# One fused attention and feed-forward layer: the neighbour product split in two, and the second tile's layer norm moved ahead of the first weight scale

## The chip, the cores and the metric

The program runs on all 8 NeuronCores of one Trainium2 chip. No core talks to another: each works on its own 256 rows (two cores share one of the four sequences and each takes half of it). The metric is the device time of the slowest core, in microseconds (us). The engines are TensorE (PE in the profile), VectorE (DVE), ScalarE (ACT), GpSimd (POOL) and SyncE (SP), whose queue issues the loads and stores.

## What is computed

For each of 4 sequences of 512 rows by 512 values, two graph-attention layers over a context of 512 x 128, and then a feed-forward with quantised weights and activations:

```python
def gat_layer(x, adj, W, a_self, a_neigh, b):
    feat = jnp.einsum('nf,hfo->hno', x, W)
    e = leaky_relu(attn_self[:, :, None] + attn_neigh[:, None, :], 0.2)
    e = e + MASK_VAL * (1.0 - adj)[None, :, :]
    out = jnp.einsum('hnm,hmo->hno', softmax(e), feat) + b[:, None, :]
    return elu(concat_heads(out))
def bitlinear(x, w):   # both operands rounded
    return einsum(act_quant(x), weight_quant(w))    # rows to 8 bit; w to -1, 0, 1 times mean(abs(w))
x = x + gat_layer(gat_layer(ctx, layernorm(x), W0, ...), layernorm(x), W1, ...)
x = x + bitlinear(silu(bitlinear(layernorm(x), W1)), W2)
```

The mask is -1e10 times (1 - layernorm(x)), so each row attends to one neighbour, the column of the largest x. The kernel builds that one-hot selection, follows it twice (the two hops), and proves at the end from norms that the shortcut holds; a general path behind a branch covers the other case and does not run here.

## The kernel before, in words

Everything is written out by hand, one program for each engine, joined by semaphores. The order of the calls in `tensor_program`, `scalar_program`, `vector_program` and `gpsimd_program` is the order in which each engine works; each engine takes its instructions strictly in turn.

1. **Front.** Four tiles of x arrive (128 rows each). For each tile t, DVE finds the largest (`largest(t)`, L963), ACT marks all that are not the largest (`mark_not_top(t)`, L831, tile `not_largest`). PE transposes the two own tiles (`turn_rows`, L682), DVE turns them into `first_hop` (L967), and PE multiplies all four tiles of `not_largest` with it (`join_hops`, L691, 16 matmuls, four for each tile, into four quarter banks). ACT and DVE turn the product into `both_hops`.
2. **Attention.** `select_ctx` (L700), `gat_first` (L707) and `gat_second` (L717, float32, eight matmuls for each own tile, started on `bias_second`, L711, which adds the bias) with an elu behind each. `exp_second(t)` (ACT L881) and `elu_second(t)` (DVE L990) end it.
3. **Layer norm.** For each own tile t, DVE adds the attention (`add_attention`, L994), centres (`centre`, L999), finds the step (L1005, L1006) and rounds (L1009, L1010; before, these four are `round_x`). ACT squares and sums (`square_x2`, L887), POOL makes the reciprocal root (`x_rstd`, L637, L638) and the factor that undoes the quantisation (`x_dequant`, L644).
4. **First weights.** 4 MB arrive in nine loads (`ff_raw`). Each piece is summed in magnitude (`sum_pieces(0, n)`: DVE L978, pieces 0 to 3, 6 and 8; ACT L861, pieces 4, 5 and 7). PE adds the sums over partitions (`weight_total`, L737), DVE makes the scale (`weight_scale`, L1014 to L1018), and then ACT (L868) and DVE (L1023) round four pieces each, and DVE clips four blocks (`clip_block`, L1033). PE needs one clipped block for each quarter of `hidden(t)` (L756), which ACT takes through silu (`silus`, L899).
5. **Second weights and output.** The same for the second matrix, then `turn_h` (L766) of the rounded hidden rows (`round_h`: POOL L650, and for tile 1 half on DVE, L1057), `project` (L778), and `result` (L1063), stored by SP.

`keep_clock(n, ...)` (L677) issues n matmuls on a constant tile whose product nobody reads; they only keep PE busy. PE's clock has two levels, 1.2 and 2.4 GHz, and the profile shows it as a share: 0.50 and 1.00.

## Time and profile before

| | |
|---|---|
| median of 3 runs | 65.52 us (65.46 to 65.87) |
| the profiled execution | 65.51 us |
| its span on the slowest core (core 0) | 63.6 us, so 1.9 us lie outside it |
| spans of the 8 cores | 61.3 to 63.6 us |
| busy share of core 0 | PE 80%, DVE 72%, ACT 67%, PEld 37%, POOL 30% |
| loads | 11.0 MB read, the last of them at about 37 us |

The span runs from a core's first instruction to its last. PE's share contains the matmuls of `keep_clock`, so it is no measure of how near PE is to its limit. What sets the end is read from stages and their waits.

### The profile page before, as it was taken

The page shows a single profiled execution, that of the slowest core. Times are in us where ns is not written, and L with a number is a line of the kernel's source. Part 1 is how long each engine was busy: PE and PEld are TensorE (multiplying, and loading weights), DVE is VectorE, ACT ScalarE, POOL GpSimd, SP SyncE. Part 2 cuts the span into 40 slices and gives each one's busy share as a digit, 9 for nine tenths or more (in the row PEclk, how much of TensorE's full clock was granted, in tenths as well). Part 3 has the DMA queues.
Part 4 walks back from the last instruction along what each step waited for, and adds up shares of the span by engine and source line. Part 5 has one row for each costly group of instructions (what it writes and reads, how often), then busy time and mean ns, then how long its engine had stood idle before and what let it go on. Part 6 is the DMA issues. An engine that isn't in the chain of part 4 may idle for free.

```text
span 63.6 us, 814 instructions; the slowest of 8 cores (61.3 to 63.6 us)
## 1 busy us (share of the span) xinstructions
PE 50.6 (80%) x228; PEld 23.6 (37%) x228; DVE 45.6 (72%) x97; ACT 42.9 (67%) x75; POOL 18.9 (30%) x39
## 2 busy tenths in 40 slices
PE   0799679999799999965748876799999979999200
PEld 0234135765654234323222422344564714334000
DVE  3240870059789989993999999999797987993700
ACT  1731296067899799279999099976999999950000
POOL 4200033000130000288989800269048500600000
PEclk9999996579999999999999999999999999999975
DMA  0795989999999999999999820000000000000361
GB/s 0 185 254 124 309 303 355 304 355 332 304 360 317 331 342 344 355 309 345 340 332 359 314 76 0 0 0 0 0 0 0 0 0 10 0 0 0 108 213 34
DMA packets 4186, 11.64 MB, mean 183 GB/s; under 512 B 465, under 2 KB 721, under 8 KB 4178
## 3 DMA queue, kind: packets, MB, share of 16 engines
q1 hardware_dynamic: 4176, 11.55, 56.5%
q8 instruction: 3, 0.05, 0.3%
q14 instruction: 5, 0.04, 0.3%
q10 hardware_dynamic: 2, 0.00, 0.0%
HBM read 11.02 MB, written 0.52 MB: 181 GB/s over the span
## 4 chain that ended last, share of the span: by engine, by line
PE 38%; ACT 21%; POOL 14%; DVE 13%; issue 7%; DVEq 1%; ACTq 0%; POOLq 0%
PE bank_pair L677 7%; ACT w2q L861 7%; PE bank_pair L756 6%; PE bank L717 6%; PE bank_pair L691 5%; ACT hidden L899 5%; PE bank L778 4%; ACT hqT L905 3%; PE bank L700 3%; PE bank_pair L707 3%; POOL x_dequant L644 3%; ACT w2q L868 3%; POOL far L605 2%; DVE w2q L1023 2%; POOL x_rstd L638 2%
## 5 line engine op out<-in xcount | busy, mean ns | idle before, releaser
L978 DVE TENSOR_REDUCE w_sums<-ff_raw 128x1 f32<-128x1024 f32 (+1 forms) x9 | 9.6, 1090 | 0.0
L756 PE MATMUL bank_pair<-w1q,xqT 128*128 128x512 bf16 x32 | 7.6, 379 | 2.3 <-issue 1.7
L677 PE MATMUL bank_pair<-clock_fill 128*128 128x512 bf16 x22 | 7.6, 497 | 2.1 <-DVE clock_fill L1099 2.1
L677 PE MATMUL bank<-clock_fill 128*128 128x512 bf16 x34 | 8.5, 379 | 0.0
L778 PE MATMUL bank<-w2q,hqT 128*128 128x512 bf16 x32 | 7.8, 380 | 0.5 <-DVE w2q L1040 0.3
L717 PE MATMUL bank<-w,hT 128*128 128x512 f32 x16 | 7.4, 603 | 0.0
L899 ACT ACTIVATE hidden<-bank_pair,x_dequant 128x1024 f32<-128x1024 f32 x4 | 4.4, 1114 | 2.6 <-POOL x_dequant L644 2.0
L861 ACT ACTIVATE w2q<-ff_raw 128x1024 bf16<-128x1024 f32 (+1 forms) x6 | 5.9, 978 | 0.0
L756 PEld LDWEIGHTS bank_pair<-w1q,xqT 128*128 128x128 bf16 x32 | 2.8, 97 | 7.0 <-issue 3.1
L831 ACT ACTIVATE not_largest<-x_rows,top 128x512 f16<-128x512 f32 x4 | 2.7, 714 | 4.0 <-DVE top L963 4.0
L1045 DVE TENSOR_REDUCE h_block_max<-hidden 128x1 f32<-128x1024 f32 x4 | 4.9, 1213 | 0.4 <-ACT hidden L899 0.4
L778 PEld LDWEIGHTS bank<-w2q,hqT 128*128 128x128 bf16 x32 | 2.9, 97 | 5.1 <-DVE w2q L1040 2.1
L677 PEld LDWEIGHTS bank_pair<-clock_fill 128*128 128x128 bf16 x22 | 2.4, 124 | 5.7 <-issue 3.0
L650 POOL TENSOR_SCALAR h_rounded<-hidden,h_absmax 128x2048 f16<-128x2048 f32 (+1 forms) x2 | 3.7, 1826 | 2.9 <-DVE h_absmax L1052 2.9
L677 PEld LDWEIGHTS bank<-clock_fill 128*128 128x128 bf16 x34 | 3.2, 100 | 3.4 <-issue 0.6
L868 ACT ACTIVATE w2q<-ff_raw,w_scale 128x1024 int16<-128x1024 f32 x4 | 4.5, 1150 | 0.0
L717 PEld LDWEIGHTS bank<-w,hT 128*128 128x128 f32 x16 | 2.9, 189 | 4.0 <-issue 3.9
L868 ACT ACTIVATE w1q<-ff_raw,w_scale 128x1024 int16<-128x1024 f32 x4 | 4.3, 1132 | 0.0
L1040 DVE TENSOR_SCALAR w2q<-w2q 128x1024 bf16<-128x1024 int16 (+1 forms) x9 | 3.4, 396 | 0.8 <-ACT w2q L868 0.7
L905 ACT ACTIVATE hqT<-bank_pair 128x1024 bf16<-128x1024 f16 x4 | 4.0, 1014 | 0.0
L972 DVE TENSOR_SCALAR both_hops<-bank_pair 128x256 f32<-128x256 f32 x2 | 0.8, 420 | 4.3 <-PE bank_pair L691 4.3
L595 POOL TENSOR_SCALAR far<-top 128x1 f32<-128x1 f32 x4 | 1.1, 297 | 8.6 <-DVE x_rounded L1010 8.6
(107 smaller groups left out, 91.2 us busy)
## 6 DMA issues: line engine op xcount, KB each, us to landing
ff_raw<-in_ff SPq DMA_DIRECT2D x14, 512.0 KB, 15.7
x_rows<-in_x SPq DMA_DIRECT2D x4, 256.0 KB, 4.3
w<-in_w SPq DMA_DIRECT2D x2, 512.0 KB, 10.3
ff_raw<-in_ff SPq DMA_DIRECT2D x4, 256.0 KB, 16.0
ctx_b_a<-in_ctx SPq DMA_DIRECT2D x1, 266.0 KB, 6.2
w<-in_w SPq DMA_DIRECT2D x1, 256.0 KB, 6.8
out<-result SPq DMA_DIRECT2D x1, 256.0 KB, 2.7
out<-result SPq DMA_DIRECT2D x2, 128.0 KB, 2.7
```

Of the source, the lines that this page charges most:

```text
L650: nc.gpsimd.tensor_scalar(h16[:, t, 0:width], hid[:, t, 0:width], ham[:, t, 2:3], ROUND16, ALU.mult, ALU.add).then_inc(hq, 1)
L677: nc.tensor.matmul(unused[:, 0:D], fill[:, 0:P], fill[:], start=True, stop=True)
L717: last = nc.tensor.matmul(ps_g[t][:], hT[:, c, t * P:(t + 1) * P], w1[:, c, :], start=False, stop=(c == KD - 1))
L756: last = nc.tensor.matmul(ps_1[f], xqT[:, t, kc, :], w1q[:, f, kc, :], start=(kc == 0), stop=(kc == KD - 1))
L778: last = nc.tensor.matmul(ps_out[t][:], hqT[:, t, kc, :], w2q[:, kc, :], start=(n == 0), stop=(kc == sum(PROJECT[-1]) - 1))
L861: nc.scalar.activation(halves(wq, i, first, count), halves(raw, i, first, count), ACT.Abs, accum_out=wsums[:, i, n:n + 1]).then_inc(summed ...
L868: nc.scalar.activation(piece(wint, i, j), piece(raw, i, j), ACT.Copy, scale=wscale[:, i:i + 1]).then_inc(rounded[i]["act"], 2)
L899: nc.scalar.activation(hid[:, t, first * D:(first + count) * D], pair[first // 2][:, at:at + count * D], ACT.Silu, scale=xdq[:, t:t + 1]). ...
L905: nc.scalar.activation(hqT[:, t, h:h + HK].rearrange("p c n -> p (c n)"), ps_h[t][:, h * P:(h + HK) * P], ACT.Copy, bias=-ROUND16).then_in ...
L978: nc.vector.tensor_reduce(wsums[:, i, n:n + 1], halves(raw, i, first, count), AX.X, ALU.add, apply_absolute_value=True).then_inc(summed[i] ...
L1040: nc.vector.tensor_scalar(halves(wq, 1, first, count), halves(wint, 1, first, count), -1.0, 1.0, ALU.max, ALU.min).then_inc(wq_done[1], 1)
L1045: link.add(nc.vector.tensor_reduce(hmx[:, t, n:n + 1], hid[:, t, first * D:(first + count) * D], AX.X, ALU.max, apply_absolute_value=True))
```

## The change

- **PE, front.** 8 instead of 9 matmuls of `keep_clock` stand first; `turn_rows(1)` follows `turn_rows(0)` at once; `join_hops` takes a range of tiles and is called for tiles 0 and 1, then `bias_second(0)` and two matmuls of `keep_clock`, then for tiles 2 and 3. The two waits for x tiles go. DVE takes `largest(1)` ahead of `first_hop(0)`, and `first_hop(1)` ahead of `largest(2)`.
- **DVE, layer norm.** `round_x` is split into `step_x` (maximum and step) and `round_x` (factor and rounding). For tile 1, `elu_second`, `add_attention`, `centre` and `step_x` now stand ahead of `weight_scale(0)`; only `round_x(1)` stays behind the clips. `sum_pieces(0, 3)` moves from ahead of tile 0's layer norm to behind it.
- **The factor of tile 0.** `first_dequant` on DVE, behind the first two rounded pieces, takes the place of POOL's `x_dequant(0)`. POOL makes `x_rstd(0)` ahead of `row_distances` instead of behind it.
- **PE, ahead of the weight total.** A wait for load 6 of the first weights and four matmuls of `keep_clock`.
- **ACT.** `copy_yT`, `exp_second(0)` and `copy_xT(0)` change places with squares, a sum and the table load.
- **Round of tile 1's hidden rows.** POOL takes all 2048 columns; DVE's half goes.
- **Store.** The last 128 KB are issued from ACT's queue instead of SP's.

```diff
@@ -578,10 +578,8 @@
             load(1, j)
         sp.wait_ge(outr[0], 1)
         sp.dma_start(out_v[:, 0, :], res[:, 0, :]).then_inc(stored[0], 16)
-        for n in range(2):
-            part = slice(n * D // 2, (n + 1) * D // 2)
-            sp.wait_ge(outr[1], n + 1)
-            sp.dma_start(out_v[:, 1, part], res[:, 1, part]).then_inc(stored[1], 16)
+        sp.wait_ge(outr[1], 1)
+        sp.dma_start(out_v[:, 1, 0:D // 2], res[:, 1, 0:D // 2]).then_inc(stored[1], 16)
         sp.wait_ge(verdict_ready, 1)
 
...
@@ -635,19 +633,18 @@
             s = slice(t, t + 1)
             pool.wait_ge(xsq_done, t + 1)
             link(nc.gpsimd.tensor_scalar(xve[:, s], xss[:, s], 1.0 / D, EPS * D * D, ALU.mult, ALU.add))
-            link(nc.gpsimd.tensor_tensor(xrs[:, s], xve[:, s], nhalf[:, 0:1], ALU.pow))
-
-        def x_dequant(t):
-            s = slice(t, t + 1)
-            pool.wait_ge(scaled[0], 1)
-            pool.wait_ge(xstep, t + 1)
-            nc.gpsimd.tensor_scalar(xdq[:, s], xan[:, s], xrs[:, s], wdeq[:, 0:1], ALU.mult,
+            nc.gpsimd.tensor_tensor(xrs[:, s], xve[:, s], nhalf[:, 0:1], ALU.pow).then_inc(xrs_set, 1)
+
+        def x_dequant():
+            pool.wait_ge(xrs_set, OT)
+            pool.wait_ge(xdq_set, 1)
+            pool.wait_ge(xstep, OT)
+            nc.gpsimd.tensor_scalar(xdq[:, 1:2], xan[:, 1:2], xrs[:, 1:2], wdeq[:, 0:1], ALU.mult,
                                     ALU.mult).then_inc(xdq_set, 1)
 
         def round_h(t):
             pool.wait_ge(hscale[t], 1)
-            width = FF // 2 if t else FF
-            nc.gpsimd.tensor_scalar(h16[:, t, 0:width], hid[:, t, 0:width], ham[:, t, 2:3], ROUND16,
+            nc.gpsimd.tensor_scalar(h16[:, t, :], hid[:, t, :], ham[:, t, 2:3], ROUND16,
                                     ALU.mult, ALU.add).then_inc(hq, 1)
 
         for i in (ident16, ident):
...
@@ -658,12 +655,10 @@
         link(nc.gpsimd.memset(phalf[:], 0.5))
         square_ctx()
         farthest_context()
-        pool.wait_ge(xq, 1)
+        x_rstd(0)
         row_distances()
-        x_rstd(0)
-        x_dequant(0)
         x_rstd(1)
-        x_dequant(1)
+        x_dequant()
         round_h(0)
         round_h(1)
         spread_factors()
...
-        def join_hops():
-            for r in range(RT):
+        def join_hops(rows):
+            for r in rows:
                 pe.wait_ge(not_top, r + 1)
                 if r == 0:
                     pe.wait_ge(first_hop_set, OT)
...
         def turn_h(t):
             pe.wait_ge(hq, t + 1)
-            if t:
-                pe.wait_ge(hq_right, 1)
             pe.wait_ge(silu[1], 2 * t + 2)
             for k in range(KF):
                 last = nc.tensor.transpose(ps_h[t][:, k * P:(k + 1) * P], h16[:, t, k * P:(k + 1) * P], ident16[:])
...
 
         pe.wait_ge(cols_set, 1)
         pe.wait_ge(ident_set, 1)
-        keep_clock(9, quarter[3])
+        keep_clock(8, quarter[3])
         turn_rows(0)
-        pe.wait_ge(x_in[1], 16)
+        turn_rows(1)
         keep_clock(3, quarter[3])
-        turn_rows(1)
+        join_hops(range(0, 2))
         bias_second(0)
-        pe.wait_ge(x_in[RT - 1], 16)
-        keep_clock(2, quarter[3])
-        join_hops()
+        keep_clock(2, single[0])
+        join_hops(range(2, RT))
         select_ctx()
         gat_first()
         keep_clock(2, single[0])
@@ -799,6 +791,8 @@
         gat_second(1, range(KD))
         keep_clock(4, single[0])
         turn_x(0)
+        pe.wait_ge(ff_in[0][6], 16)
+        keep_clock(4, single[1])
         weight_total(0)
         keep_clock(8, quarter[3])
         hidden(0, range(0, FC))
...
         warm(ACT.Exp)
         for t in range(RT):
             mark_not_top(t)
-        square_small(N_B0, 0, KD)
-        square_small(N_A, KD, 4 * D // P)
         squares(0)
         both_hops(0)
         both_hops(2)
+        square_small(N_B0, 0, KD)
+        square_small(N_A, KD, 4 * D // P)
         squares(1)
+        copy_yT()
         squares(2)
-        copy_yT()
-        squares(3)
         for c in range(KD):
             exp_first(c)
+        squares(3)
         square_w0()
         square_w1(0)
+        exp_second(0)
         square_w1(1)
-        exp_second(0)
         sum_pieces(0, 4)
         sum_pieces(0, 5)
         square_x2(0)
         exp_second(1)
-        copy_xT(0)
-        sum_pieces(0, 7)
         act.wait_ge(warmed, 1)
         warm(ACT.Silu)
+        sum_pieces(0, 7)
+        copy_xT(0)
         round_pieces(0, range(NP))
         silus(0, 0, 2)
         silus(0, 2, 2)
...
         act.wait_ge(warmed, 2)
+        act.wait_ge(outr[1], 2)
+        act.dma_start(out_v[:, 1, D // 2:], res[:, 1, D // 2:]).then_inc(stored[1], 16)
         act.wait_ge(verdict_ready, 1)
...
-        def round_x(t):
+        def step_x(t):
             s = slice(t, t + 1)
             dve.wait_ge(xc_done, t + 1)
             link(nc.vector.tensor_reduce(xam[:, s], xc[:, t, :], AX.X, ALU.max, apply_absolute_value=True))
             nc.vector.tensor_scalar(xan[:, s], xam[:, s], QMIN_CENTRED * D, 1.0 / QMAX, ALU.max,
                                     ALU.mult).then_inc(xstep, 1)
+
+        def round_x(t):
+            s = slice(t, t + 1)
             dve.wait_ge(xstep, t + 1)
             link(nc.vector.reciprocal(xA[:, s], xan[:, s]))
             nc.vector.tensor_scalar(q16[:, t, :], xc[:, t, :], xA[:, s], ROUND16, ALU.mult, ALU.add).then_inc(xq, 1)
+
+        def first_dequant():
+            dve.wait_ge(xrs_set, 1)
+            nc.vector.tensor_scalar(xdq[:, 0:1], xan[:, 0:1], xrs[:, 0:1], wdeq[:, 0:1], ALU.mult,
+                                    ALU.mult).then_inc(xdq_set, 1)
...
-        def round_h(t):
-
-            dve.wait_ge(hscale[t], 1)
-            nc.vector.tensor_scalar(h16[:, t, FF // 2:], hid[:, t, FF // 2:], ham[:, t, 2:3], ROUND16,
-                                    ALU.mult, ALU.add).then_inc(hq_right, 1)
-
...
         nc.vector.memset(neg_one[:], -1.0)
         nc.vector.memset(fill[:], 0.0).then_inc(cols_set, 1)
         largest(0)
+        largest(1)
         first_hop(0)
-        largest(1)
+        first_hop(1)
         largest(2)
         largest(3)
-        first_hop(1)
         both_hops(1)
         both_hops(3)
...
         for c in range(KD):
             elu_first(c)
         sum_pieces(0, 2)
-        sum_pieces(0, 3)
         elu_second(0)
         add_attention(0)
         centre(0)
+        step_x(0)
         round_x(0)
+        sum_pieces(0, 3)
+        elu_second(1)
+        add_attention(1)
         sum_pieces(0, 6)
         sum_pieces(0, 8)
-        elu_second(1)
+        centre(1)
+        step_x(1)
         weight_scale(0)
         round_piece(0, 1)
         round_piece(0, 3)
+        first_dequant()
         clip_block(0)
         round_piece(0, 4)
         clip_block(1)
         round_piece(0, 6)
         clip_block(2)
         clip_block(3)
-        add_attention(1)
-        centre(1)
         round_x(1)
         hidden_max(0, 0, 0, 2)
         sum_pieces(1, 1)
@@ -1140,7 +1141,6 @@
         hidden_max(1, 0, 0, 2)
         hidden_max(1, 1, 2, 2)
         scale_h(1, 2)
-        round_h(1)
         sum_pieces(1, 8)
...
             nc.sync.wait_ge(stored[0], 16)
-            nc.sync.wait_ge(stored[1], 32)
+            nc.scalar.wait_ge(stored[1], 32)
```

On VectorE, between tile 0's layer norm (the first row) and the first weight scale (the rows on `w_sum` and `w_scale`; `gat_out` and `x_after_attention` are `elu_second` and `add_attention`), there stands before:

```order
L1010 TENSOR_SCALAR x_rounded<-x_centred,x_factor 128x512
L978 TENSOR_REDUCE w_sums<-ff_raw 128x1 x2
L990 SCALAR_TENSOR_TENSOR gat_out<-elu_exp_second,bank 128x512
L1014 TENSOR_REDUCE w_sum<-bank 128x1
L1016 TENSOR_SCALAR w_dequant<-w_sum 128x1
L1018 RECIPROCAL w_scale<-w_dequant 128x1
```

and now:

```order
L1009 TENSOR_SCALAR x_rounded<-x_centred,x_factor 128x512
L974 TENSOR_REDUCE w_sums<-ff_raw 128x1
L986 SCALAR_TENSOR_TENSOR gat_out<-elu_exp_second,bank 128x512
L990 SCALAR_TENSOR_TENSOR x_after_attention,x_sum<-gat_out,x_rows 128x512
L974 TENSOR_REDUCE w_sums<-ff_raw 128x1 x2
L995 TENSOR_SCALAR x_centred<-x_after_attention,x_sum 128x512
L1001 TENSOR_REDUCE x_absmax<-x_centred 128x1
L1002 TENSOR_SCALAR x_step<-x_absmax 128x1
L1018 TENSOR_REDUCE w_sum<-bank 128x1
```

Four instructions of tile 1 have moved ahead of the scale, `elu_second(1)` ahead of the last two sums, and one sum has moved in from ahead of tile 0.

On TensorE, at the start of the program, there stands before:

```order
L677 MATMUL bank_pair<-clock_fill 128x512 x9
L682 MATMUL bank<-ident,not_largest 128x128 x4
L677 MATMUL bank_pair<-clock_fill 128x512 x3
L682 MATMUL bank<-ident,not_largest 128x128 x4
L711 MATMUL bank<-ones_over_b,ones 128x512
L677 MATMUL bank_pair<-clock_fill 128x512 x2
L691 MATMUL bank_pair<-first_hop,not_largest 128x256 x16
```

and now:

```order
L672 MATMUL bank_pair<-clock_fill 128x512 x8
L677 MATMUL bank<-ident,not_largest 128x128 x8
L672 MATMUL bank_pair<-clock_fill 128x512 x3
L686 MATMUL bank_pair<-first_hop,not_largest 128x256 x8
L706 MATMUL bank<-ones_over_b,ones 128x512
L672 MATMUL bank<-clock_fill 128x512 x2
L686 MATMUL bank_pair<-first_hop,not_largest 128x256 x8
```

The sixteen matmuls of the product stand in two groups of eight, and both transposes ahead of them.

On TensorE, from the second attention product to the first hidden product, there stands before:

```order
L717 MATMUL bank<-w,hT 128x512 x4
L677 MATMUL bank<-clock_fill 128x512 x4
L744 MATMUL bank<-ident,x_rounded 128x128 x4
L737 MATMUL bank<-w_sums,ones 128x9
L677 MATMUL bank_pair<-clock_fill 128x512 x8
L756 MATMUL bank_pair<-w1q,xqT 128x512 x8
```

and now:

```order
L712 MATMUL bank<-w,hT 128x512 x4
L672 MATMUL bank<-clock_fill 128x512 x4
L739 MATMUL bank<-ident,x_rounded 128x128 x4
L672 MATMUL bank<-clock_fill 128x512 x4
L732 MATMUL bank<-w_sums,ones 128x9
L672 MATMUL bank_pair<-clock_fill 128x512 x8
L751 MATMUL bank_pair<-w1q,xqT 128x512 x16
```

Four matmuls on the constant tile have come between the transposes of tile 0 and the weight total.

## Rows read from the trace of the kernel before

**Rows 1.** Spans of the cores and their mean granted TensorE clock.
```profile
core 0: 63.6 us, clock 0.955
...
core 2: 61.9 us, clock 1.000
```

**Rows 2.** Timeline, core 0, PE (start, us, engine line op, idle before).
```profile
10.27 3.52 PE L691 MATMUL bank_pair<-first_hop,not_largest 128*128 128x256 f16 x16
```

**Rows 3.** Page, core 0: busy tenths and granted clock in 40 slices of 1.59 us.
```profile
ACT  1731296067899799279999099976999999950000
...

```

**Rows 4.** Timeline, core 2, ACT and PE in the front.
```profile
8.71 1.12 PE L711 MATMUL bank<-ones_over_b,ones 2*128 2x512 f32 x2
...
9.41 0.72 ACT L831 ACTIVATE not_largest<-x_rows,top 128x512 f16<-128x512 f32 x1 [0.34 <-DVE top L963]
...
10.21 1.91 PE L691 MATMUL bank_pair<-first_hop,not_largest 128*128 128x256 f16 x16
```

**Rows 5.** Timeline, core 2, DVE from tile 0's elu to the first rounding.
```profile
21.75 0.68 DVE L990 SCALAR_TENSOR_TENSOR gat_out<-elu_exp_second,bank 128x512 f32<-128x512 f32 x1
...
25.29 1.22 DVE L978 TENSOR_REDUCE w_sums<-ff_raw 128x1 f32<-128x1024 f32 x1
...
26.69 0.69 DVE L978 TENSOR_REDUCE w_sums<-ff_raw 128x1 f32<-128x512 f32 x1 [0.17 <-DMA ff_raw<-in_ff]
...
28.47 0.17 DVE L1014 TENSOR_REDUCE w_sum<-bank 128x1 f32<-128x9 f32 x1 [0.51 <-PE bank L737]
...
29.13 1.42 DVE L1023 TENSOR_SCALAR w1q<-ff_raw,w_scale 128x1024 int16<-128x1024 f32 x2
```

**Rows 6.** Timeline, core 2, ACT around the last sums.
```profile
23.93 1.06 ACT L861 ACTIVATE w1q<-ff_raw 128x1024 bf16<-128x1024 f32 x1 [0.22 <-DMA ff_raw<-in_ff]
...
25.63 0.69 ACT L881 ACTIVATE elu_exp_second<-bank,neg_one 128x512 f32<-128x512 f32 x1
```

**Rows 7.** Timeline, core 0, DVE from the first rounding to tile 1's layer norm.
```profile
30.49 1.42 DVE L1023 TENSOR_SCALAR w1q<-ff_raw,w_scale 128x1024 int16<-128x1024 f32 x2
...
34.45 1.29 DVE L1033 TENSOR_SCALAR w1q<-w1q 128x2048 bf16<-128x2048 int16 x2
...
35.66 0.69 DVE L994 SCALAR_TENSOR_TENSOR x_after_attention<-gat_out,x_rows 128x512 f32<-128x512 f32 x1
...
37.82 0.16 DVE L1009 RECIPROCAL x_factor<-x_step 128x1 f32<-128x1 f32 x1
```

**Rows 8.** Timeline, core 0, ACT from the rounding to the sums of the second weights.
```profile
30.69 4.25 ACT L868 ACTIVATE w1q<-ff_raw,w_scale 128x1024 int16<-128x1024 f32 x4
...
36.48 2.12 ACT L899 ACTIVATE hidden<-bank_pair,x_dequant 128x1024 f32<-128x1024 f32 x2 [1.53 <-POOL x_dequant L644]
...
38.49 1.06 ACT L861 ACTIVATE w2q<-ff_raw 128x1024 bf16<-128x1024 f32 x1
```

**Rows 9.** Timeline, core 0, PE: the weight total and the last two hidden blocks.
```profile
29.32 0.39 PE L737 MATMUL bank<-w_sums,ones 128*128 128x9 f32 x2 [1.30 <-ACT w1q L861]
...
35.24 1.89 PE L756 MATMUL bank_pair<-w1q,xqT 128*128 128x512 bf16 x8 [0.27 <-issue]
```

**Rows 10.** Timeline, core 0, POOL: the factor, and the rounding of hidden rows.
```profile
34.65 1.74 POOL L644 TENSOR_SCALAR x_dequant<-x_step,x_rstd,w_dequant 128x1 f32<-128x1 f32 x1
...
42.56 1.98 POOL L650 TENSOR_SCALAR h_rounded<-hidden,h_absmax 128x2048 f16<-128x2048 f32 x1 [0.47 <-DVE h_absmax L1052]
46.97 1.68 POOL L650 TENSOR_SCALAR h_rounded<-hidden,h_absmax 128x1024 f16<-128x1024 f32 x1 [2.43 <-DVE h_absmax L1052]
```

**Rows 11.** Timeline, core 0, PE: the transposes of tile 1's hidden rows.
```profile
49.92 1.06 PE L766 MATMUL bank_pair<-ident,h_rounded 128*128 128x128 f16 x16
```

**Rows 12.** Timeline, core 0, DVE: the three results.
```profile
58.44 1.74 DVE L1063 SCALAR_TENSOR_TENSOR result<-bank,h_absmax,x_after_attention 128x512 f32<-128x512 f32 x3 [1.08 <-PE bank L778]
```

**Rows 13.** Line L584, core 0: the last two stores, ns min/median/max, first and last start.
```profile
L584 SPq DMA_DIRECT2D out<-result x2: 431/696/960, 59.8 to 60.8; - x2
```

More of the change, by code:

```diff
@@ L533, in one_neighbour @@
     ct_act, ct_dve = one("ct_act"), one("ct_dve")
-    y_mm, yT_cp, h0_mm, e0, h0_done, g1_mm, e1, x2_done, xc_done, xsq_done, xstep, xdq_set = (one(n) for n in (
-        "y_mm", "yT_cp", "h0_mm", "e0", "h0_done", "g1_mm", "e1", "x2_done", "xc_done", "xsq_done", "xstep", "xdq_set"))
+    y_mm, yT_cp, h0_mm, e0, h0_done, g1_mm, e1, x2_done, xc_done, xsq_done, xstep, xrs_set, xdq_set = (one(n) for n in (
+        "y_mm", "yT_cp", "h0_mm", "e0", "h0_done", "g1_mm", "e1", "x2_done", "xc_done", "xsq_done", "xstep", "xrs_set", "xdq_set"))
     xq, xT, xqT_ready, hq = (one(n) for n in ("xq", "xT", "xqT", "hq"))
@@ L538, in one_neighbour @@
     f1, silu, hscale = each("f1_"), each("silu"), each("hscale")
-    hTt, hqT_ready, hq_right = one("hTt"), one("hqT"), one("hq_right")
+    hTt, hqT_ready = one("hTt"), one("hqT")
     f2, outr, stored = (each(n) for n in ("f2_", "outr", "stored"))
```

## The prediction

> **What bounds the kernel now.** I read the cores first. Core 0 is the slowest at 63.6 us with a mean granted clock of 0.955; core 2 has 61.9 us at 1.000 [rows 1]. So something that is not in the program costs one core 1.7 us, and the kernel's time is that core's. The clock line of the page says where: it falls from 9 to 6 and 5 in the seventh to ninth slice [rows 3]. There stands the product that joins the two hops, and it takes 3.52 us on core 0 [rows 2] and 1.91 us on core 2 [rows 4]: 1.6 us, nearly the whole distance.
>
> Then the stage of the first weights. On core 2 DVE waits for the last load until 26.69 us [rows 5], and ACT waited for its second piece until 23.93 us [rows 6]. These loads were issued at the start and don't depend on PE, so everything that lies behind them can't come earlier by a better front. In the third view, the timeline from the first rounding on, core 0 rounds from 30.49 us [rows 7]; ACT's four roundings end 4.25 us after 30.69, and then ACT waits 1.53 us for the factor that POOL makes [rows 8, 10]. From there ACT's line reads 9 in almost every slice [rows 3]: behind 38.49 us (I call this point S, where the second silu of tile 0 is done and ACT goes on to the second weights [rows 8]) ACT carries the time, so what moves S moves the end by as much.
>
> **The front.** On core 2 the product ended at 10.21 + 1.91 = 12.12 us. From the start of the bias to the start of the product (the bias and two filling matmuls) lie 10.21 - 8.71 = 1.50 us [rows 4]; half the product is 0.96. Now the first half, the bias, the fill and the second half follow each other, and the first half no longer waits for tiles 2 and 3. The second half does: tile 3's marks are ready at 9.41 + 0.72 = 10.13 us [rows 4], and its four matmuls take 0.48, so the product ends at 10.6 at the earliest, a gain of 1.5 at most; at least it gains nothing. I take 10.9, a gain of 1.2 us on core 2, since only the last matmuls are tied to tile 3. On core 0, where the product ended at 10.27 + 3.52 = 13.79 [rows 2], the gain is 2.9 us, if the clock holds. It should hold more often: before its fall PE had stood idle between short groups, and now the transposes, the fill and the first half stand close together.
>
> **How much of it reaches the first weight scale.** This is worked out on core 2. Tile 0's elu starts on DVE at 21.75 - 1.2 = 20.55. Its layer norm ran from 21.75 to 25.29, 3.54 us [rows 5], so it ends at 24.1, and the moved sum (1.22) ends at 25.3. `elu_second(1)` needs `exp_second(1)`. That stood at 25.63 for 0.69 us, behind a piece that started at 23.93 only because its load came then [rows 6]: it ends at 26.32 again, and DVE waits 1.0 us. From there DVE has, ahead of the scale: elu 0.68, the two sums 1.22 and 0.69 [rows 5], and the moved part of tile 1's norm. That part ran from 35.66 to 37.82, so 2.16 us [rows 7]. The sum is 4.75, less about 0.15 for overlapping ends: 4.6. So the scale starts at 30.95, where it stood at 28.47. From its first instruction to the first rounding are 0.66 us [rows 5], so the first rounding R is at 31.6 us. Before, R was 29.13 on core 2 and 30.49 on core 0 [rows 5, 7].
>
> The move is not free, then. Its cover would have been DVE's idle time ahead of the scale, 0.51 us on core 2 [rows 5], and what the front gives; but the front's gain is eaten by the load. For a core whose load lands early, the wait of 1.0 us goes and R is 30.6 by DVE's own queue; core 0 shows no wait for that piece, so R lies between 30.6 and 31.6 on every core. The kernel's time is the slowest of eight, and core 2's load shows that such a core exists: I take 31.5.
>
> **From R to S.** Before, S - R = 38.49 - 30.49 = 8.00 us [rows 7, 8]. The factor of tile 0 is now one DVE instruction of some 0.15 us behind two roundings, its root made long before, where POOL took 1.74 us beside DVE's copies [rows 10]. ACT's first silu then starts as its roundings end, at R + 0.2 + 4.25 = R + 4.45, instead of R + 5.99. But the second silu needs the fourth block. The last two clips started at R + 3.96 [rows 7], now 0.15 later, and the last two blocks took PE 1.89 us from 35.24 = R + 4.75 [rows 9]: now R + 4.9 to R + 6.7. So the second silu runs at the earliest from R + 6.6 to R + 7.6. Of the 1.53 us that ACT waited only 0.4 is won; PE is late next. The bounds are 0 and 1.53.
>
> S on the slowest core is 31.5 + 7.6 = 39.1, where it was 38.49: **+0.6 us**.
>
> **Behind S.** ACT's order is unchanged, so the shift is handed on. What DVE has no longer to do there (2.16 us of tile 1's norm, the half of `round_h(1)`) frees DVE, but PE's second hidden product waits for ACT's copy, which stands behind a sum in ACT's queue. `round_h(1)` is now whole on POOL. A whole one took 1.98 us alone, and half of one took 1.68 beside DVE's half [rows 10]. It starts 0.1 us behind its scale at 46.97, ends at 48.95 by the first price and at 50.33 by twice the second; PE's transposes stand at 49.92, behind the second weight total [rows 11]. I take the first, which is hidden, since DVE sums there now and rounds nothing; the second would add 0.4. The Trainium skill (GPSIMD Engine Reference, section 8, Key points) says that GpSimd shares its SBUF interfaces with VectorE and is held up by VectorE's 2-port modes or by two SBUF inputs. By that rule a sum beside it costs nothing and the first price holds; by the rate of the row of 1.68 the sum would be 0.4 us higher.
>
> **The stores.** The three results end at 58.44 + 1.74 = 60.18 us [rows 12], but the last store was issued at 60.8, behind the one before it, which took up to 0.96 us on SP's queue [rows 13]. ACT is idle by then [rows 3] and can issue at 60.25. Bounds are 0 and 0.6; I take **-0.45**, near the distance between the rows, less a little for the two transfers together.
>
> **Edits that cost nothing.** The wait for load 6 with four filling matmuls stands in PE's idle time: what is queued behind it is `weight_total(0)`, which waits longer for DVE's sums, at 29.5 us. The table load ahead of ACT's last sum, and the copy of tile 0's rows behind it, stay ahead of DVE's sums too. POOL's row distances come later in the program's order and are needed only for the verdict.
>
> **Sum.** Against the profiled execution of 65.51 us (span 63.6 and 1.9 around it; the median is 65.52, the same): 65.51 + 0.6 - 0.45 = 65.66, so 65.7 us. The measurement of this kernel can tell about 1% from no change, 0.66 us; this forecast lies within it.
>
> **Rivals.**
> 1. *The clock falls ahead of the first hidden product: slower.* Before, PE idled 1.30 us ahead of the weight total [rows 9] and the clock held. Now its transposes of tile 0 come earlier (tile 0's norm ends at 24.1) and the total later (29.5): even with the four filling matmuls behind load 6 PE stands idle for about 3 us. In the front, gaps of this kind in sum preceded the fall on core 0. It decides if it strikes on any of eight cores and reaches the hidden blocks. The same fall cost 3.52 - 1.91 = 1.6 us; some 0.4 of it hides in the gaps of the blocks that DVE paces. That gives 65.7 + 1.2 = 66.9 us. For it speaks the long gap, against it that the eight filling matmuls stand between the total and the blocks. Chance 0.25.
> 2. *Loads come early on the slow cores: faster.* R is then DVE's own 30.6 to 30.8 on all cores, S is 0.8 earlier than forecast, and the time 64.8 us. For it: no wait for that piece on core 0; against: core 2's wait. Chance 0.17.
> 3. *The clock still falls in the front.* Tile 1's second product then comes 1.6 us later than reckoned, its exp ends at about 26.8 instead of 26.3, and R moves by 0.5: 66.2 us. Chance 0.12.
> 4. *The split gives nothing* (the first half waits all the same). Then DVE gets to `elu_second(1)` at 26.5, by its own queue, instead of 26.3: 65.9 us, inside the forecast.
>
> **How the numbers follow.** The forecast, with the last rival and the 0.4 of POOL, has 0.46; it spreads from 65.1 to 66.2. Slower by over 1% (above 66.18): 0.25 of the first rival, half of the third, and 0.05 of the forecast's upper end, 0.36. Faster by over 1% (below 64.86): half of the second rival and the case that more than 0.4 of ACT's wait is won, 0.14. Within 1%: 0.50. The range of 64.8 to 67.0 takes in the second rival and the first, and leaves out a deeper fall of the clock.
>
> **What would show it.** Right: the product of core 0 in two groups at a clock of 1.00, ending near 11 us; the first rounding at 31 to 31.6 us on the slowest core, with DVE busy without a gap from `elu_second(1)` to the scale; no wait of ACT on POOL's factor but one of about 1 us on PE between the two silus; S at about 39; the last store issued within 0.1 us of the last result. Wrong: a rounding that starts before 30.3 us (then DVE had more room than I count), a clock of 0.50 near 30 to 37 us, or a time behind S that is not the old one.

## The result, and the profile after

The changed kernel is **slower**: 67.22 us as the median of four executions (66.78 to 68.76), beside 65.69 us for the kernel before on the same chip (65.46 to 65.99). The ratio is 1.024, with an interval of 1.015 to 1.033. The forecast was 65.7 us with a range up to 67.0; the time lies above it. (Comparisons leave disturbed executions out: e3 and e13 have only one left and so no ratio, and the profiled executions of e1, e3 and e10 were themselves disturbed ones, so their rows show what each core did and not what it is worth in time.)

The profiled execution took 67.19 us. R is again the start of the first rounding on DVE, S the start of ACT's first sum of the second weights. Its cores:

```profile
core 0: 63.9 us, clock 0.987
...
core 2: 65.2 us, clock 0.939
...
core 6: 64.8 us, clock 0.940
core 7: 64.3 us, clock 0.973
```

Beside [rows 1] the slowest core has gone from 63.6 to 65.2 us, and low clocks are still there. The clock line of the page of before (core 0, slices of 1.59 us), which belongs beside the one of ACT in [rows 3]:

```profile
PEclk9999996579999999999999999999999999999975
```

and ACT's and the clock's line of the page of after (core 2, slices of 1.63 us):

```profile
ACT  1715185869976999922993549976999999930000
PEclk9999999999999999996555799999999999999996
```

The fall has moved from 10 us, where the hops are joined, to 30 to 37 us, where the first hidden blocks stand. The front first. PE on core 2 (columns as in [rows 2]):

```profile
7.87 1.03 PE L686 MATMUL bank_pair<-first_hop,not_largest 128*128 128x256 f16 x8
8.83 1.12 PE L706 MATMUL bank<-ones_over_b,ones 2*128 2x512 f32 x2
9.88 0.61 PE L672 MATMUL bank<-clock_fill 128*128 128x512 bf16 x2
10.33 1.04 PE L686 MATMUL bank_pair<-first_hop,not_largest 128*128 128x256 f16 x8
```

The product now ends at 11.37 us, and on all eight cores between 10.3 and 11.5, at a clock of 1.00, where before it ended at 12.12 on core 2 [rows 4] and at 13.79 on core 0 [rows 2]. This part does what it should. Next, DVE on core 2 up to the first rounding, the rows that answer to [rows 5]:

```profile
24.29 1.21 DVE L974 TENSOR_REDUCE w_sums<-ff_raw 128x1 f32<-128x1024 f32 x1
25.49 0.69 DVE L986 SCALAR_TENSOR_TENSOR gat_out<-elu_exp_second,bank 128x512 f32<-128x512 f32 x1
26.21 0.69 DVE L990 SCALAR_TENSOR_TENSOR x_after_attention<-gat_out,x_rows 128x512 f32<-128x512 f32 x1
...
26.83 1.80 DVE L974 TENSOR_REDUCE w_sums<-ff_raw 128x1 f32<-128x1024 f32 x2
28.56 0.50 DVE L995 TENSOR_SCALAR x_centred<-x_after_attention,x_sum 128x512 f32<-128x512 f32 x1
29.09 0.69 DVE L1001 TENSOR_REDUCE x_absmax<-x_centred 128x1 f32<-128x512 f32 x1
29.81 0.15 DVE L1002 TENSOR_SCALAR x_step<-x_absmax 128x1 f32<-128x1 f32 x1
29.88 0.16 DVE L1018 TENSOR_REDUCE w_sum<-bank 128x1 f32<-128x9 f32 x1
...
30.53 1.42 DVE L1027 TENSOR_SCALAR w1q<-ff_raw,w_scale 128x1024 int16<-128x1024 f32 x2
```

DVE has no gap. `elu_second(1)` and the add stand ahead of the last two sums, so the weight total waits for them; the centring, the largest value and the step stand behind the sums, so the scale waits for those: the total's matmuls start at 28.78 and end at 29.14, and it is read at 29.88, 1.1 us after their start where that was 0.50 before (29.32 on PE [rows 9], 29.82 on DVE, core 0). R is 30.53 here and 30.4 to 30.8 on all eight cores. PE on core 2 shows the idle times that the later sums and the later scale make, one ahead of the total and one behind the fill, to be read beside [rows 9]:

```profile
25.65 1.03 PE L672 MATMUL bank<-clock_fill 128*128 128x512 bf16 x4
28.78 0.36 PE L732 MATMUL bank<-w_sums,ones 128*128 128x9 f32 x2 [2.10 <-DVE w_sums L974]
29.00 2.70 PE L672 MATMUL bank_pair<-clock_fill 128*128 128x512 bf16 x8
32.83 3.57 PE L751 MATMUL bank_pair<-w1q,xqT 128*128 128x512 bf16 x8 [1.14 <-issue]
36.62 1.74 PE L751 MATMUL bank_pair<-w1q,xqT 128*128 128x512 bf16 x7 [0.22 <-issue]
```

PE is idle for 2.10 us ahead of the total (1.30 before). The eight filling matmuls behind it take 2.70 us where before they took 1.89, and the first two hidden blocks, 8 matmuls, take 3.57 where two blocks at full clock take two times 1.02. (Of the eight matmuls of the last two blocks one has left no record.) The granted clock of these stretches (core 2, then core 0, which kept its clock; columns: window, length, busy us and instructions of PE, PEld, DVE, ACT and POOL, clock, DMA share, GB/s):

```profile
29.90:32.80 2.90, 1.80 (x5) 0.36 (x4) 2.72 (x9) 2.28 (x3) 1.23 (x3) 0.50 0.98 326
32.80:36.60 3.80, 3.57 (x8) 1.35 (x10) 3.61 (x7) 2.06 (x3) 0.00 (x0) 0.50 1.00 326
36.60:40.00 3.40, 3.26 (x17) 1.45 (x16) 2.33 (x3) 2.55 (x3) 0.00 (x0) 0.98 0.25 92
```

```profile
29.90:32.80 2.90, 1.01 (x5) 0.28 (x3) 2.72 (x9) 2.28 (x3) 1.24 (x4) 1.00 0.99 348
```

0.50 is the lower level, 1.2 GHz. Core 2 was not alone in this. On cores 1, 2, 3, 4 and 6 the clock was down already under the eight filling matmuls, behind idle times of 2.1 to 2.4 us ahead of the total; on cores 1, 3 and 4 it was back at 1.00 when the blocks came, as PE of core 1 shows:

```profile
28.85 0.36 PE L732 MATMUL bank<-w_sums,ones 128*128 128x9 f32 x2 [2.23 <-DVE w_sums L974]
29.06 3.48 PE L672 MATMUL bank_pair<-clock_fill 128*128 128x512 bf16 x8
32.90 1.02 PE L751 MATMUL bank_pair<-w1q,xqT 128*128 128x512 bf16 x4 [0.35 <-issue]
```

On core 7 the fill ran at full clock in 1.89 us, PE then stood idle for 1.93 us, and the clock fell in the second block. ACT on core 2 pays for it, beside [rows 8]:

```profile
30.52 4.27 ACT L862 ACTIVATE w1q<-ff_raw,w_scale 128x1024 int16<-128x1024 f32 x4 [2.46 <-DVE w_scale L1022]
36.52 1.11 ACT L893 ACTIVATE hidden<-bank_pair,x_dequant 128x1024 f32<-128x1024 f32 x1 [1.74 <-PE bank_pair L751]
38.48 1.12 ACT L893 ACTIVATE hidden<-bank_pair,x_dequant 128x1024 f32<-128x1024 f32 x1 [0.85 <-PE bank_pair L751]
39.49 1.05 ACT L855 ACTIVATE w2q<-ff_raw 128x1024 bf16<-128x1024 f32 x1
```

The wait on POOL's factor (1.53 us in [rows 8]) has gone, and waits on PE, 1.74 and 0.85 us, stand in its place. S is 39.49, so S - R is 8.96 on core 2. It is 7.87 to 7.89 on the five cores whose clock was 1.00 in the blocks and 8.96, 8.79 and 9.06 on cores 2, 6 and 7.

Behind S nothing changed in length. The three results, to be read beside [rows 12], start 19.95 us behind S, as before; and the whole `round_h(1)` on POOL takes 1.97 us, beside [rows 10]:

```profile
59.44 1.74 DVE L1061 SCALAR_TENSOR_TENSOR result<-bank,h_absmax,x_after_attention 128x512 f32<-128x512 f32 x3 [1.09 <-PE bank L771]
```

```profile
47.96 1.97 POOL L647 TENSOR_SCALAR h_rounded<-hidden,h_absmax 128x2048 f16<-128x2048 f32 x1 [2.79 <-DVE h_absmax L1056]
```

The stores of core 2 in the view of DMAs (count, KB each, median us from issue to landing):

```profile
out<-result SPq DMA_DIRECT2D x1, 128.0 KB, 2.5
out<-result ACTq DMA_DIRECT2D x1, 128.0 KB, 3.8
```

The sum against the profiled execution of before: S +1.00, the rest of the kernel up to the last result 0, from there to the end of the span +0.6 (3.4 to 4.0), outside the span +0.1: 1.7 us, and 65.5 + 1.7 = 67.2.

### The profile page after: what moved, and what is told of

The parts are those of the page before. It is cut to its first block, busy times and chain, and to the rows that moved or that the text cites. A ratio compares the mean times of both kernels' runs of the same rounds, so it can differ in the third digit from the quotient of the medians.

```text
span 65.2 us, 811 instructions; the slowest of 8 cores (63.7 to 65.2 us)
## 1 busy us (share of the span) xinstructions
PE 51.2 (79%) x227; PEld 23.5 (36%) x231; DVE 45.5 (70%) x97; ACT 42.9 (66%) x75; POOL 16.3 (25%) x38
## 4 chain that ended last, share of the span: by engine, by line
PE 41%; ACT 20%; DVE 17%; issue 7%; DMA 6%; DVEq 1%; SPq 1%; ACTq 0%
PE bank_pair L751 14%; ACT w2q L855 7%; DMA x_rows<-in_x 6%; PE bank L712 5%; PE bank_pair L672 5%; DVE w_sums L974 4%; PE bank L771 4%; ACT hqT L899 3%; PE bank L695 3%; PE bank_pair L702 3%; ACT hidden L893 3%; ACT w2q L862 2%; PE bank_pair L686 2%; DVE w2q L1027 2%; DVE x_after_attention L990 2%
## 5 line engine op out<-in xcount | busy, mean ns | idle before, releaser
L751 PE MATMUL bank_pair<-w1q,xqT 128*128 128x512 bf16 x31 | 8.9, 446 | 2.6 <-issue 1.4
L672 PE MATMUL bank<-clock_fill 128*128 128x512 bf16 x38 | 9.7, 379 | 0.1
L672 PE MATMUL bank_pair<-clock_fill 128*128 128x512 bf16 x19 | 7.1, 535 | 2.1 <-DVE clock_fill L1097 2.1
L751 PEld LDWEIGHTS bank_pair<-w1q,xqT 128*128 128x128 bf16 x32 | 3.5, 113 | 8.5 <-issue 4.5
L672 PEld LDWEIGHTS bank<-clock_fill 128*128 128x128 bf16 x40 | 3.7, 99 | 4.4 <-issue 1.3
L647 POOL TENSOR_SCALAR h_rounded<-hidden,h_absmax 128x2048 f16<-128x2048 f32 x2 | 3.9, 1970 | 2.9 <-DVE h_absmax L1056 2.8
L959 DVE MAX8 top<-x_rows 128x8 f32<-128x512 f32 x4 | 2.7, 692 | 2.7 <-DMA x_rows<-in_x 2.7
```

Source lines behind the costliest of these rows:

```text
L647: nc.gpsimd.tensor_scalar(h16[:, t, :], hid[:, t, :], ham[:, t, 2:3], ROUND16, ALU.mult, ALU.add).then_inc(hq, 1)
L672: nc.tensor.matmul(unused[:, 0:D], fill[:, 0:P], fill[:], start=True, stop=True)
L751: last = nc.tensor.matmul(ps_1[f], xqT[:, t, kc, :], w1q[:, f, kc, :], start=(kc == 0), stop=(kc == KD - 1))
```

## The experiments

All are compared with the kernel before on the same chip. Values of R and S are of the profiled execution of each, over its eight cores.

**e7, the kernel before with its last store from ACT.** The store alone.

```diff
-        for n in range(2):
-            sp.wait_ge(outr[1], n + 1)
-            sp.dma_start(out_v[:, 1, part], res[:, 1, part]).then_inc(stored[1], 16)
+        sp.wait_ge(outr[1], 1)
+        sp.dma_start(out_v[:, 1, 0:D // 2], res[:, 1, 0:D // 2]).then_inc(stored[1], 16)
...
+            act.wait_ge(outr[1], 2)
+            act.dma_start(out_v[:, 1, D // 2:], res[:, 1, D // 2:]).then_inc(stored[1], 16)
```

> The kernel before with the last 128 KB stored from ACT's queue. If ACT's store is slow to land (3.0 to 3.9 us instead of 2.7), the end stands 3.6 us behind the last result instead of 3.3 and the time rises by 0.3 to 0.4. If the earlier issue gains as predicted, it falls by 0.45. By what the run with the store put back suggests, the two cancel and nothing is measured: 65.8.

Measured: ratio 1.001 (0.993 to 1.009). The store is issued 0.08 us behind the last result, as forecast, but lands 2.8 to 3.7 us later, where the last one of SP's queue took 2.1 to 2.9 in the kernel before. From the last result to the end of the span it is 3.4 us as a mean of the cores, 3.3 before: what the earlier issue wins, the longer way takes. (The 0.45 us of the forecast would be a ratio of 0.993, which lies just at the edge of the interval.)

**e2, the changed kernel with its last store back on SP's queue.**

> The changed kernel with the last 128 KB stored from SP's queue, as before. If the store from ACT's queue costs its longer way to landing (3.0 to 3.9 us on the eight cores, 2.7 from SP), the end comes 3.4 us behind the last result instead of 4.0, and the time falls by about 0.6 us, to 66.6. If the issue from an idle engine gains as predicted, the time rises by 0.4, to 67.6.

Measured: ratio 1.015 (1.008 to 1.021), an interval that overlaps the one of the changed kernel. From the last result to the end of the span it still took 3.8 us as a mean of its cores (3.6 in the changed kernel, 3.3 before). So this tail of the changed kernel is not put right by the queue, and what lengthens it stays open. It need not be the change: e6, which leaves the stores of the kernel before as they are, has 3.7 us too. The clock was at 0.50 in the hidden blocks of cores 3, 6 and 7, with S - R of 8.8 to 9.0.

**e6, the kernel before with half its fill behind the weight total.** This makes the gap in a kernel that is otherwise untouched.

```diff
         weight_total(0)
-        keep_clock(8, quarter[3])
+        keep_clock(4, quarter[3])
```

> The kernel before with 4 instead of 8 filling matmuls behind the first weight total, nothing else: PE's idle time ahead of the first hidden block grows from 1.2 to 2.1 us, as long as in the changed kernel. If idle time there drops the clock, some of the cores show 0.50 during the hidden blocks, their distance from first rounding to the second weights' first sum grows from 8.0 to up to 9.1 us, and the time rises by 0.5 to 1.0, to 66.5 us or more. If the changed kernel's fall has another reason, nothing changes: 65.8.

Measured: ratio 1.014 (1.006 to 1.023). The clock fell to 0.50 in the hidden blocks of every core, S - R is 8.2 to 9.4 instead of 8.0. PE of core 1:

```profile
29.50 1.21 PE L677 MATMUL bank_pair<-clock_fill 128*128 128x512 bf16 x4
32.54 5.69 PE L756 MATMUL bank_pair<-w1q,xqT 128*128 128x512 bf16 x14 [1.83 <-issue]
```

An idle time of 1.83 to 2.06 us ahead of the blocks (1.20 before), behind four filling matmuls instead of eight, is enough by itself to bring the clock down on all eight cores and to make the kernel slower, by 1.4% (0.6 to 2.3).

**e1, the changed kernel with 14 filling matmuls ahead of the weight total instead of 4.**

> The changed kernel with 14 instead of 4 filling matmuls between load 6 and the first weight total, nothing else. If the clock made the hidden blocks late (it stood at 0.50 there on cores 2, 6 and 7), PE has no idle stretch of 2 us ahead of the total, the clock stays at 1.00 from 28 to 38 us on all cores, the distance from the first rounding to the first sum of the second weights is 7.9 us on all of them instead of up to 9.1, and the time falls by about 0.8 us, from 67.2 to 66.4. If the later scale alone is the cause, nothing changes: 67.2.

Measured: ratio 1.013 (1.006 to 1.019). The eight fills behind the total took 1.89 us everywhere, but the clock fell a block later, in the second hidden block of three cores, where S - R was 9.0 to 9.1. Closing one gap of the two, as its rows show, does not keep the clock up in the blocks.

**e5, the same with 13 filling matmuls behind the total as well.**

```diff
-        keep_clock(4, single[1])
+        keep_clock(14, single[1])
...
         weight_total(0)
-        keep_clock(8, quarter[3])
+        keep_clock(13, quarter[3])
```

> The changed kernel with both of PE's idle stretches around the first weight total filled: 14 instead of 4 filling matmuls ahead of it and 13 instead of 8 behind it. With 14 ahead alone, the clock still fell to 0.50 in the second hidden block on two cores, after 1.95 us of idle time behind the fill. If that stretch is what is left of the cause, no core shows a clock under 1.00 between 27 and 38 us, the distance from the first rounding to the first sum of the second weights is 7.9 us on all cores, and the time is 66.2 us (0.8 to 1.0 less than the changed kernel, still a little above the one before). If the clock falls for another reason, some cores still show 0.50 and the time stays at 67 us or above.

Measured: ratio 1.012 (1.004 to 1.021). PE of core 0:

```profile
25.73 3.52 PE L672 MATMUL bank<-clock_fill 128*128 128x512 bf16 x13
29.08 0.28 PE L732 MATMUL bank<-w_sums,ones 128*128 128x9 f32 x2
29.22 2.96 PE L672 MATMUL bank_pair<-clock_fill 128*128 128x512 bf16 x12
32.63 1.02 PE L751 MATMUL bank_pair<-w1q,xqT 128*128 128x512 bf16 x4 [0.44 <-issue]
```

No core was under 1.00 from 29 to 38 us, and S - R was 7.84 to 7.90 on all eight. That is the clock's part by the traces, up to 1.2 us in S - R on the cores that it struck. The times don't show it: e5 can't be told from e1, and its interval overlaps the changed kernel's. The kernel is still not faster than the one before, since R stays at 30.1 to 31.2, where e4 below has 28.4 to 30.3: what is left is the later scale.

**e3, e1's fill and e2's store together.**

> Both edits of the two runs before. If clock and store are two separate causes, their gains add: 67.2 - 0.8 - 0.6 = 65.8 us, no different from the kernel before. If one of them is none, it is 66.4 or 66.6.

Measured: one execution, 67.38 us, no ratio; the clock fell in the second block on three cores. It tells nothing that e1 and e2 don't.

**e4, the changed kernel with tile 1's norm put back behind the clips**, `elu_second(1)` behind the sums, and the store on SP. The split front and DVE's factor stay.

```diff
-        elu_second(1)
-        add_attention(1)
         sum_pieces(0, 6)
         sum_pieces(0, 8)
-        centre(1)
-        step_x(1)
+        elu_second(1)
         weight_scale(0)
...
+        add_attention(1)
+        centre(1)
+        step_x(1)
```

> The changed kernel with the last store on SP, and tile 1's addition, centring and step behind the clips again, its elu behind the sums, as before. The split front and VectorE's factor of tile 0 remain. If the moved norm makes the first weight scale late, the first rounding comes at about 28.9 us instead of 30.5, bound by the last load; PE's idle stretch ahead of the total is short, so the clock holds; the first sum of the second weights starts at about 36.8 and the time is 63.9 us, 1.8 below the kernel before. If the norm had been hidden, the time is that of the run without the clock's fall, 65.8.

Measured: ratio 0.984 (0.980 to 0.988), faster than the kernel before. R is 28.4 to 30.3, on six of eight cores under 29.4; the clock is 1.00 at the blocks of all cores. DVE of core 2, the core with the latest load:

```profile
25.75 2.93 DVE L974 TENSOR_REDUCE w_sums<-ff_raw 128x1 f32<-128x1024 f32 x3
28.60 0.68 DVE L986 SCALAR_TENSOR_TENSOR gat_out<-elu_exp_second,bank 128x512 f32<-128x512 f32 x1
29.60 0.17 DVE L1018 TENSOR_REDUCE w_sum<-bank 128x1 f32<-128x9 f32 x1 [0.31 <-PE bank L734]
```

Against e2, which differs from it only in the place of tile 1's elu and norm, the move costs 3%, 2 us, the clock's fall included.

**e8 and e11, the kernel before with the split front alone.**

```diff
-        def join_hops():
-            for r in range(RT):
+        def join_hops(rows):
+            for r in rows:
...
+        keep_clock(3, quarter[3])
+        join_hops(range(0, 2))
...
+        keep_clock(2, single[0])
+        join_hops(range(2, RT))
```

> The kernel before with the split product alone: the order of the transposes, both halves and the fills of the changed kernel, and ACT's small squares behind the product. The product ends at 10.3 to 11.5 us on all cores at a clock of 1.00, where it ended at 13.4 to 13.8 on four of them. If the first weights' loads then bound the scale, the first rounding is at 28.4 to 29.2 on all cores instead of up to 30.5, the factor from GpSimd still costs 1.5 us, and the time is 65.8 - 1.3 = 64.5 us. If the front is no cause of anything, 65.8.

> The split front alone once more, with more rounds and beside the other two on one chip, to narrow its interval. If the earlier ratio of 0.971 is right: 0.965 to 0.977, first rounding at most 30.2 us, clock 1.00 at the join and at the hidden blocks. If it was luck of few runs: above 0.985.

Measured: ratios 0.971 (0.956 to 0.986) and, with more rounds, 0.979 (0.973 to 0.986). The join (the product in the front) ends at 10.5 to 11.7 us, R is at most 30.2, and the clock is 1.00 in the blocks of all cores (on cores 0 to 3 of e11 it was 0.81 in a stretch ahead of them, between 21 and 29 us). This one part of the change makes the faster kernel, 64.4 us beside 65.7.

**e10, the split front with tile 0's factor made on DVE.**

> The kernel before with the split front, and besides tile 0's factor made on DVE behind two roundings; the norm of tile 1 stays behind the clips. Theory (PE's last block is late next, so that the earlier first silu brings little): S - R 7.85 instead of 8.00, about 0.15 us faster than the split front alone, ratio to before 0.965 to 0.975. Rival (the forecast of my prediction for this step): S - R 7.6, 0.4 us faster than the split front alone.

Measured: ratio 0.974 (0.966 to 0.983), not to be told from e11. S - R is 7.84 to 7.85 on all cores, so the theory's 7.85 holds and not the 7.6 of my forecast. ACT of core 0 shows that PE is late next:

```profile
34.23 1.11 ACT L896 ACTIVATE hidden<-bank_pair,x_dequant 128x1024 f32<-128x1024 f32 x1 [0.28 <-PE bank_pair L754]
36.36 1.11 ACT L896 ACTIVATE hidden<-bank_pair,x_dequant 128x1024 f32<-128x1024 f32 x1 [1.01 <-PE bank_pair L754]
```

**e9, the kernel before with tile 1's add and centring alone moved ahead of the scale.**

> The kernel before, with one part of the change alone: tile 1's add and centring stand ahead of the first weight scale; the front is the old one, and POOL still makes the factor. Theory (the moved norm delays the scale, and the longer stretch between the weight total and the first hidden block lets the clock fall): the sums and the weight total stay where they were, the first rounding moves by the two instructions less DVE's idle time there, about +0.8 us on each core, and PE's idle time ahead of the first hidden block grows from 1.2 to about 2 us, so that some cores run the blocks at 0.50 and S - R is 8.9 to 9.4 there: 66.3 to 67.3 us, ratio 1.012 to 1.025. Rival (the norm is only moved work, paid back behind the clips): the same time as before, ratio 1.00, clock 1.00 at the blocks.

Measured: ratio 1.000 (0.995 to 1.006). The rival's time came out. The clock did fall on two of the eight cores (1 and 4, two of the four whose join had ended by 11.5 us), but not on the slow ones, whose R is 30.8 to 30.9 where it was 30.3 to 30.5 and whose S - R fell from 8.0 to 7.73. So the first theory, that the move costs wherever it is made, was wrong in this form.

**e12, the split front with the same two instructions moved.** It asks whether the early front makes them dear.

> The kernel before with the split front and with tile 1's add and centring ahead of the first weight scale (the sum of the two experiments that had ratios 0.979 and 1.000 by themselves). Theory (the early front makes the move dear): with the join early on every core the two instructions lie behind the weight total on every core, 1.1 us from the total's reading to where it was before, so the first rounding is at 28.9 to 30.7 where the front alone had 27.9 to 29.6; PE's idle time ahead of the blocks grows to about 2 us, the clock falls in the blocks of some cores, S - R is 8.6 to 9.0 there: ratio 0.993 to 1.005, two thirds or more of the front's gain is lost. Rival (the two instructions cost nothing here either; what costs is the rest of the move): ratio 0.975 to 0.985.

Measured: ratio 1.002 (0.997 to 1.008), where the front alone had 0.979. Of two parts, one with 0.979 and one with 1.000 by themselves, the sum has 1.002: the move takes back the whole gain. R is 28.4 to 29.8, and four cores fell to 0.50 in the blocks with S - R of 8.6 to 9.0; the other four have 7.66 to 7.69. On those four S is 36.1 to 36.7, no later than the 36.0 to 37.6 of e11; on the four that fell it is 37.7 to 38.3. So here the loss is the clock's. PE of core 5, which fell, and the cores' spans:

```profile
27.46 0.36 PE L737 MATMUL bank<-w_sums,ones 128*128 128x9 f32 x2 [1.69 <-DVE w_sums L977]
27.68 1.89 PE L677 MATMUL bank_pair<-clock_fill 128*128 128x512 bf16 x8
31.87 5.30 PE L756 MATMUL bank_pair<-w1q,xqT 128*128 128x512 bf16 x16 [2.31 <-issue]
```

```profile
core 0: 60.8 us, clock 1.000
...
core 5: 63.9 us, clock 0.965
```

**e13, the same with 13 filling matmuls behind the total.**

> The same with 13 filling matmuls behind the weight total instead of 8, which close the stretch in which PE stood idle. Theory: no core at 0.50 in the hidden blocks, S - R 7.7 to 7.9 everywhere, first rounding as in the kernel without them, so 0.5 to 0.9 us faster than it: ratio 0.985 to 0.992. Rival (the clock is not what costs): the same time as the kernel with 8.

Measured: one execution, 64.8 us (e12's are 65.4 to 66.3), no ratio. No core is at 0.50 in the blocks, S - R is 7.69 to 7.74 on all eight, though R is up to 30.45. PE of core 5, idle 1.23 us instead of 2.31:

```profile
27.27 2.96 PE L677 MATMUL bank_pair<-clock_fill 128*128 128x512 bf16 x13
31.46 1.02 PE L756 MATMUL bank_pair<-w1q,xqT 128*128 128x512 bf16 x4 [1.23 <-issue]
```

The profile says that the fall in the blocks is gone. What that is worth in time is not shown: this is one execution of six, and e5's ratio does not tell it either. The worth stands on S - R alone.

## Why the prediction was wrong

**The steps that failed** are two terms of the sum. The first is the clock at the hidden blocks, which the likeliest case put at nothing. Its mechanism stood in the text as rival 1, and its price was nearly right: +1.2 us was said, and the cores that fell show 0.9 to 1.2 us in S - R, 1.1 on core 2, which set the time. What was wrong is its chance, 0.25. I weighed one core's idle time against the fill behind the total. But it has to strike only one of eight cores to set the time, and it struck the blocks of three in the profiled execution, three in e2 and four in e12. I also counted only the gap ahead of the total (3 us said, 2.1 to 2.4 measured) and not the second one, behind the fill: the norm makes the scale read the total 0.6 us later than before, and PE idles 1.96 us there on a core at full clock instead of 1.20. Five cores fell behind the first gap, and on three of them the filling matmuls took the fall up, as I had said against the rival; core 7 fell behind the second. e1 and e6 show falls with the first gap closed or as it was before.

The second is the store and the end of the kernel: -0.45 us was forecast and +0.6 measured, of which more below. In the prediction's terms, from 65.66 us: R 1.0 us earlier than forecast, S - R 0.3 us longer at full clock, 1.1 us for the clock, 1.05 us at the end, 0.1 us outside the span: 67.2. The time of rival 1, 66.9 us, lay inside the range. What took the measured time past 67.0 is the end, and that it went past by only 0.2 is luck, since R's error hid as much as the clock cost.

**The front** was right: product in two groups at a clock of 1.00, end at 11.37 for the 10.9 forecast on core 2.

**R** was sized too late: 31.5 forecast, 30.4 to 30.8 measured, against the lower bound of 30.6. The wait of 1.0 us for a late load was not there, as the condition of rival 2 had it; ACT's `exp_second(1)` ended at 25.3 to 25.8 in this execution. But rival 2's time did not follow, since the clock fell. Loads come at other times in each execution (`exp_second(1)` ended at 26.9 on one core of e4 and at 27.4 on one of e1), so one core's load in one trace was a weak ground for 31.5.

**From R to S** I gave 7.6 and the undisturbed cores show 7.87. The rows of the prediction give 7.9 when they are added rightly. The last two clips came where I put them (34.62 on core 0, R + 4.08, for R + 4.11), and so did the last two blocks (35.40, R + 4.86, for R + 4.9). But 4.9 + 1.89 is 6.8 and not 6.7, and I let the second silu start at R + 6.6, ahead of their end, where it starts 0.1 us behind it: at 37.40, R + 6.86. Of ACT's 1.53 us only 0.12 was won, within the bounds.

**S** came out at 39.49 for a forecast of 39.1, by errors of opposite sign: R 1.0 us early, S - R 1.4 us long, 1.1 of it the clock's. That the two nearly cancel is luck.

**The store** was forecast at -0.45. The issue was as forecast, 0.08 us behind the result, but the landing took 3.8 us, where the last store from SP took 2.7 on core 0 before. e7 gives the term as about 0. The rest is a tail that was 0.6 us longer than before: e2 has it with SP's queue too, and its cause stays open. Together they make 1.05 us of the miss of 1.5.

**Behind S** the forecast was right: 19.95 us both times, and `round_h(1)` took 1.97, the first of the two prices; it ended at 49.93, and PE's transposes started at 50.92, so it was hidden. I had called the 1.98 us of before a price alone, wrongly: it ran from 42.56 us beside DVE's sum and maximum (42.38 to 44.71). The Trainium skill (GPSIMD Engine Reference, section 8, Key points) puts the contention of GpSimd with VectorE down to 2-port modes and to instructions with two SBUF inputs. The trace agrees as far as it goes, 1.97 us beside a sum; no run here shows the rounding alone.

**Rivals 3 and 4** did not come: the clock was 1.00 in the front on all cores, and the first half of the product started at 7.87 us, ahead of the bias.

**Where the front's gain went**, which the profile of before could not show in one number: e11 has 0.979, e12 1.002, e9 1.000. On the kernel before, DVE waits ahead of the scale on a core whose front was slow, and such cores set the time; there the moved norm is nearly free. DVE of core 0 of the kernel before:

```profile
29.82 0.17 DVE L1014 TENSOR_REDUCE w_sum<-bank 128x1 f32<-128x9 f32 x1 [0.92 <-PE bank L737]
```

In e9 this wait is filled, and PE's idle time ahead of the blocks is 1.40 us on such cores. With the early front every core reaches the scale with the norm still to do: PE's idle time there is 1.65 to 2.32 us in e12, and that gap costs the clock on some cores. I had counted the front's gain as part of the cover of the move; the two take from the same idle time. The full move of the changed kernel, which also puts the elu and the add ahead of the sums, costs more still (e2 against e4, 2 us).

## What to carry to other kernels

Where an edit delays one engine's result, look at what the waiting TensorE does in the meantime: a gap that grows from 1.2 to 2 us ahead of dense matmuls can cost more than the delay (here 0.9 to 1.2 us), and with eight cores a fall that strikes each in about one case of three is the likely case, not a rival. When a change is made of parts, price each part with the others in place: two edits that are covered by the same idle time can be good or free alone and bad together. Issuing a transfer earlier is worth what it lands earlier, so the landing time on the new queue has to be read before the issue is counted as gain.

## What the runs showed of the hardware

- Ahead of the hidden blocks, idle times of PE of 0.89 to 1.33 us behind the fill left the clock at 1.00 in the blocks on all cores of e4, e8 and e11. With 1.8 to 2.3 us behind the fill it fell to 0.50 in the blocks on some cores and not on others of the same execution (in e12 core 2 with 1.89 us fell, core 6 with 2.01 us did not). With 2.1 to 2.4 us ahead of the total it fell under the fill on five cores of eight in the changed kernel; cores 0 and 2 have the same rows up to 29.0 us, and only core 2 fell. On core 2 it was down from 29.9 to 36.6 us, on core 1 from 29.2 to 32.6 us.
- A store of 128 KB issued from ACT's queue landed 2.8 to 3.9 us later on the eight cores of the changed kernel and of e7. From SP's queue, where it was the last one, it took 2.1 to 2.9 us in the kernel before and 2.1 to 3.6 us in e2, so the two overlap.
- A fall in the blocks is worth 0.9 to 1.2 us in S - R in the changed kernel, and 0.2 to 1.4 us in e6, where it set in at other times. On core 2 that is less than the 1.4 us by which PE's busy time for the four blocks grows (3.57 + 1.74 = 5.31 us, against 1.02 + 1.02 + 1.89 = 3.93 on core 0), since at full clock PE waits 0.24 us ahead of the second block and again ahead of the last two, each behind one of DVE's clips.
